# Start-up loads of an eight-core layer kernel in another order: small offset columns first, the DFT matrix and first row tiles behind the weights

## The diff under test

The three loads of bk, bv and bq into bcol go from GpSimd's queue, where they were the last of fourteen, to ACT's queue, ahead of everything, with a semaphore of their own (s_b) for which DVE's first w_add waits. ACT no longer loads ftb: SP does, once the first weight pair has landed. SP loads the first three row tiles of xp once the second pair has landed (before: the first pair). DVE waits for the five other small constants only before its copy into e127, behind the last fold.

```diff
-        CST = 128
+        CST = 80
+        s_b = sem("s_b")
...
                     if p == 0:
-                        DVE.wait_ge(s_cst, CST)
+                        DVE.wait_ge(s_b, 48)
...
+                for i, b_d in enumerate((bk_d, bv_d, bq_d)):
+                    ACT.dma_start(bcol[:, 8 * i:8 * i + 8], b_d[:, :]).then_inc(s_b, 16)
                 for p in range(3):
                     w_load(p)
-                ACT.dma_start(ftb[:, :], ft_d[:, :]).then_inc(s_ft, 16)
                 PL.dma_start(id_b[:, :], id_d[:, :]).then_inc(s_cst, 16)
                 PL.dma_start(lt_b[:, :], lt_d[:, :]).then_inc(s_cst, 16)
                 PL.dma_start(mask_f[:, :], mask_d[:, :]).then_inc(s_cst, 16)
                 PL.dma_start(wg_b[:, :], wg_d[:, :]).then_inc(s_cst, 16)
                 PL.dma_start(gbb[:, :], gb_d[:, :]).then_inc(s_cst, 16)
-                for i, b_d in enumerate((bk_d, bv_d, bq_d)):
-                    PL.dma_start(bcol[:, 8 * i:8 * i + 8], b_d[:, :]).then_inc(s_cst, 16)
...
                 SP.wait_ge(s_w[0], 32)
+                SP.dma_start(ftb[:, :], ft_d[:, :]).then_inc(s_ft, 16)
+                SP.wait_ge(s_w[1], 32)
                 for g0 in range(3):
                     sp_load(g0)
...
+                DVE.wait_ge(s_cst, CST)
                 DVE.tensor_copy(e127[:, :], id_b[:, 127:128].broadcast_to((128, 128)))
```

## What the kernel has to compute

```python
x = L0_attn_x                                  # 4 x 8192 x 1024
n = layernorm(x)
k = fft(n @ Wk.T + bk)
v = fft(n @ Wv.T + bv)
q = fft(n @ Wq.T + bq)
kv = cumsum(k * v, axis=1)
queried = kv * conj(q)
queried = queried / (1e-9 + norm(queried))
x = x + real(ifft(queried)) / sqrt(1024)
x = x + ffn(layernorm(x), w_in, w_out, w1, w2, wg, we, gb, eb)   # 8 experts, top 2 of one group
```

## Where the time went without the edit

| What | Value |
|---|---|
| Time before | 2507.74 us, median of 3 runs (2496.95 to 2515.64) |
| Profiled execution | 2500.58 us; span of its slowest core 2499.5 us, of its fastest 2446.8 us |
| Busy: PE, DVE, ACT, POOL | 2310.8 us (92%), 826.5 us (33%), 644.2 us (26%), 218.2 us (9%) |
| Chain that ended last, by engine | PE 67%, issue 13%, PEld 9%, DMA 3% |
| First fold on PE, first Gram matmul of a row tile | 46.28 us, 119.66 us from the span's start |

### One profiled run, no edit

One profiled execution on the slowest core, in us unless ns is written; L12 is line 12 of the kernel. 1 busy time (PEld: TensorE's weight loads), 2 busy tenths in 40 slices (PEclk: granted clock), 3 DMA queues, 4 the chain that ended last, 5 costly groups with the idle time before them and its releaser, 6 DMA issues.

```text
span 2499.5 us, 32580 instructions; the slowest of 8 cores (2446.8 to 2499.5 us)
## 1 busy us (share of the span) xinstructions
PE 2310.8 (92%) x11303; PEld 1071.5 (43%) x11522; DVE 826.5 (33%) x1515; ACT 644.2 (26%) x1106; POOL 218.2 (9%) x298
## 2 busy tenths in 40 slices
PE   2598999999998987999999999999999999999998
PEld 1253444444444433444444544444444444444443
DVE  3664666777772321112211111112221111111111
ACT  3651666666763211001111221111111000000000
POOL 2000000000001032000001220000000011101110
PEclk9899888999998998999999999999999999999999
DMA  6553255555546825344444664222223634453230
GB/s 182 172 188 42 73 119 114 109 112 119 119 109 108 122 54 105 103 152 101 68 76 85 200 203 136 51 57 53 51 68 103 211 103 154 164 185 117 93 107 36
DMA packets 105459, 282.64 MB, mean 113 GB/s; under 512 B 13072, under 2 KB 46352, under 8 KB 100624
## 3 DMA queue, kind: packets, MB, share of 16 engines
q0 software_dynamic: 35712, 152.43, 28.6%
q1 hardware_dynamic: 69376, 126.11, 15.0%
q10 hardware_dynamic: 144, 1.05, 0.1%
HBM read 266.79 MB, written 109.31 MB: 150 GB/s over the span
## 4 chain that ended last, share of the span: by engine, by line
PE 67%; issue 13%; PEld 9%; DMA 3%; PEldq 2%; DVE 2%; ACT 1%; DVEq 1%; another core or an unknown queue 1%; ACTq 1%; POOL 0%; SPq 0%; POOLq 0%
PE P L1183 18%; PE P L1186 17%; PE P L482 12%; PE P L1244 9%; PEld P L1488 9%; PE P L439 2%; DMA xf<-x 2%; PE P L646 2%; PE P L761 1%; PE P L307 1%; PEldq L1512 1%; DMA bcol<-bq 1%; PE P L569 1%; PE P L854 1%
## 5 line engine op out<-in xcount | busy, mean ns | idle before, releaser
L1488 PE MATMUL P<-wR,hsr 128*128 128x512 bf16 x2383 | 531.9, 383 | 29.1 <-PEq L1485 26.2
L1183 PE MATMUL P<-hiT,wir 128*128 128x512 bf16 x2009 | 486.9, 383 | 34.7 <-DVE gT L1210 22.7
L1186 PE MATMUL P<-hiT,wir 128*128 128x512 bf16 x2005 | 482.2, 380 | 2.4
L1193 ACT ACTIVATE sil<-P 128x512 bf16<-128x512 f32 x256 | 152.5, 597 | 875.4 <-PE P L1186 836.9
L1488 PEld LDWEIGHTS P<-wR,hsr 128*128 128x128 bf16 x2432 | 239.1, 99 | 321.9 <-issue 42.4
L1183 PEld LDWEIGHTS P<-hiT,wir 128*128 128x128 bf16 x2048 | 201.2, 99 | 279.0 <-issue 43.3
L1186 PEld LDWEIGHTS P<-hiT,wir 128*128 128x128 bf16 x2048 | 201.3, 98 | 244.7 <-issue 5.6
L1500 DVE SCALAR_TENSOR_TENSOR acc<-P,recs,acc 128x1024 f32<-128x1024 f32 x76 | 97.6, 1284 | 463.8 <-DVEq L1497 463.8
L1244 PE MATMUL P<-wo_b,gT 128*128 128x512 bf16 x998 | 223.8, 381 | 5.3 <-DVE gT L1210 3.9
L1210 DVE TENSOR_TENSOR gT<-sil,P 128x512 bf16<-128x512 bf16 x128 | 87.8, 688 | 374.0 <-ACT sil L1193 371.1
L1437 DVE TENSOR_TENSOR hst<-sil,P 128x512 bf16<-128x512 bf16 x128 | 88.1, 688 | 357.0 <-ACT sil L1193 357.0
(11 more groups left out here) (190 smaller groups left out, 1701.3 us busy)
## 6 DMA issues: line engine op xcount, KB each, us to landing
w_s<-w2T POOLq DMA_DIRECT2D x16, 2048.0 KB, 21.3
wR<-w_s POOLq DMA_DIRECT2D x16, 2048.0 KB, 16.7
xf<-xp SPq DMA_DIRECT2D x32, 512.0 KB, 4.6
xf<-x SPq DMA_DIRECT2D x32, 512.0 KB, 5.2
x1s<-x_sb SPq DMA_DIRECT2D x32, 512.0 KB, 6.4
x1r<-x1s SPq DMA_DIRECT2D x32, 512.0 KB, 3.8
y_s<-x1r SPq DMA_DIRECT2D x32, 512.0 KB, 2.7
hsr<-hs_s SPq DMA_DIRECT2D x32, 512.0 KB, 3.7
```

The costliest lines, as they stand in the source:

```text
L1183: PE.matmul(pa, wir[:, WS[s] + dc * 128: WS[s] + (dc + 1) * 128], rhs(dc), start=(dc == 0), stop=(dc == 7))
L1186: mi = PE.matmul(pb, wir[:, WS[s] + D + dc * 128: WS[s] + D + (dc + 1) * 128], rhs(dc), start=(dc == 0), stop=(dc == 7))
L1193: ACT.activation(sl, ab_banks(k)[0], ACTF.Silu).then_inc(sc_sil, 1)
L1488: mi = PE.matmul(P[j][:, 512 * h:512 * (h + 1)], hsr[:, s * 2048 + hc * 128: s * 2048 + (hc + 1) * 128], wR[:, SLOT[j] + hc * D + 512 * h: ...
```

## Expected

The prediction took a chain through the start-up loads, with bq's 19.21 us, as the bound: 10 to 12 us gained, 2 to 3 us given back, first fold about 9 us earlier, so 2507.7 - 9 = 2499 us, range 2489 to 2511.

## Measured

Run time went down by 0.66%.

| | Before | After |
|---|---|---|
| Time, median of 20 runs each | 2507.88 us | 2491.51 us |
| Ratio after to before, 95% interval | | 0.9934 (0.9906 to 0.9961) |
| Profiled execution: slowest core, mean of the eight spans | 2499.5, 2477.1 us | 2482.6, 2467.2 us |
| First fold on PE, mean of the cores | 46.5 us | 37.7 us |
| First Gram matmul, mean of the cores | 120.0 us | 111.6 us |

So the kernel became 0.66% faster, 16 us in the median. The last three lines are read from the traces of all eight cores: the first matmul that uses ftb, xln_all and wtk_b on each. All cores start their folds 7.4 to 9.9 us earlier, and the lead is still there when the attention begins.

A forecast was written before the change was run, and what follows sets the result against it.

The forecast's parts named there:

- the start waits for the load of bq: Start-up loads: bq, last in GpSimd's queue, takes 19.21 us, lands at 27.9 us, and only then DVE begins w_add.
- the row tiles, now behind the second pair, and DVE's statistics: Before the first fold: row tiles start later, DVE's statistics stand before the third w_add; 2 to 3 us given back.
- the fourth weight pair moves with the first w_add: Weight loads: the fourth pair is issued when the first w_add frees its slot, 32.02 us before, moving by the same.
- forecast of 37 us for the first fold: PE's first fold: expected about 9 us earlier, at 37 us, against 46.28 us before.
- the gain at the first w_add: DVE's first w_add: can begin when ACT's first sums stand, at 18 us or 2 us earlier; 10 to 12 us gained.
- the DFT matrix being out of the way of the first weights: Start-up queues: the DFT matrix no longer shares them from 1.53 us on, so ACT's first sums may stand 2 us earlier.
- one to one through PE's fixed order: PE's folds, Gram and rest run in one order, so the whole moves with the first fold, 9 us.
- forecast of 2499: Whole kernel: 2507.7 - 9 = 2499 us, 0.36% faster, range 2489 to 2511.
- a change of more than 1%: Whole kernel: faster by over 1% had chance 0.04, slower by over 1% 0.04, within 1% 0.92.

The follow-up runs named there:

- second comparison: The change as it is, again beside runs of the kernel before on the same chip, with every core's span and clock: ratio 0.9958 (0.9933 to 0.9983).

## Afterwards

### Why the prediction was right, and what it mis-sized

- Where the time was. Forecast: the start waits for the load of bq, the last small load in GpSimd's queue, before DVE can begin w_add, its sums of the weight pairs, behind which stands PE's first matmul, the first fold. This was right, and it is the main cause of the gain: the three 4 KB offset loads no longer stand behind 3 MB of weights and five small loads in GpSimd's queue. The last of them took 19.2 us from issue to landing there and 6.6 us in ACT's queue, where it was issued 6 us earlier, and the first w_add began at 15.33 us instead of 27.96. With these loads moved alone the first fold came at 38.7 us, with the full change at 37.7 and 38.7 us in two executions, before at 46.5 (means of eight cores). With the first w_add made to wait for another small load of GpSimd's queue, everything else as changed, the fold came at 45.0 us and the kernel took 1.0013 (0.9972 to 1.0054) of the time before. The loads went into another queue and ahead of the weights at once; no run separates the two.

  In the Trainium skill, DMA: Bandwidth & Descriptors, section Queues, rings and completion order says that a DMA engine takes turns between the queues that have work for it and, in its paragraph on the queues of SP and ACT, that descriptors are consumed in ring order. The trace is in line with that and doesn't prove it: small loads in ACT's queue, issued beside the first weights, landed in 2.2 to 6.6 us, and those behind the weights in GpSimd's queue took 17.5 to 19.2 us.

- What takes over. Forecast: the row tiles, now behind the second pair, and DVE's statistics give 2 to 3 us back, and the fourth weight pair moves with the first w_add. Given back were 4.2 us on the slowest cores of the two profiled executions (12.6 us at the first w_add, 8.4 at the first fold). In DVE's own row they are a wait of 3.12 us for the first row tile, which is the term that was forecast, and one of 1.23 us for ACT's sums of the fourth pair, which the forecast did not have. That pair was issued 12.6 us earlier but used only 6.1 us earlier: 13.1 us from issue to use, 6.6 before. The chain goes through it, so on this core the fold would have been as late without the wait for the row tile. The DFT matrix and three row tiles move in the same stretch, and the DMA engines are 95% busy from 14 to 30 us; that they are what makes the pair late is argued from this, and no run tests it alone. The forecast of 37 us for the first fold came out at 37.7, in part because two errors cancel: the gain at the first w_add was taken a little small (10 to 12 us for 12.6), the part given back too.

- The rest of the change. The forecast credited up to 2 us to the DFT matrix being out of the way of the first weights. The first pair was with ACT 3.0 us earlier, but with the DFT matrix and the row tiles moved alone the first fold came 0.7 us earlier, and the kernel took 0.9983 (0.9934 to 1.0032) of the time before.

- The sum. Forecast: 9 us, one to one through PE's fixed order. The lead of 8.8 us at the first fold was 8.6 us at the first projection of the attention (7.8 and 6.9 us in a second execution of the change). With DVE held back until the first fold was 12.3 us later than before, the mean span of the cores rose by 11.2 us at equal clock (a straight line of mean span against mean granted clock takes the clock out), or by 15.7 us with the steeper slope that the runs on a second chip give. So a shift of the start counts about once, and not twice. On one chip and at like clock (0.9808 and 0.9806) the change made the mean over the cores fall from 2472.0 to 2461.7 us, 10.3 us.

- The size that was off. The median moved by 16.4 us to 2491.51 us, 7.5 us under the forecast of 2499. The step from the start to the slowest of eight cores was taken one to one; in the two profiled executions the mean of the cores moved by 9.9 us and the slowest core by 16.9. A core's span goes with its granted clock (about 2 us for each 0.001 over the 13 runs of the change that were compared), and in those runs the slowest core lay anywhere from 2469.6 to 2502.1 us. A second comparison gave a ratio of 0.9958 (0.9933 to 0.9983), or about 10 us, and the first interval, 0.9906 to 0.9961, also holds 10 us at its edge. So it is not shown that the slowest core gains more than about 10 us; the surplus in the median can be scatter. Between 1 and 4 us of the mean, over what the first fold shows, have no place in the trace that was found; the slope of the clock correction is uncertain by about as much, and whether they are real stays open.

- The chance of a change of more than 1% was put at 8% in both directions together; the measured 0.66% lies within 1%.

### What to carry to other kernels

A few KB that the first step needs go ahead of the bulk loads, here in a queue that the bulk doesn't use, and the wait for them is separate from the wait for constants that are needed later. Which of the two counts, the place or the queue, was not separated. Once the wait is gone, look at what the DMA engines do in that stretch: here they went from 71% to 95% busy, so what is left to try is fewer bytes ahead of the first fold, for instance the row tiles behind the fourth weight pair; that was not tried. For a gain of about half a per cent on eight cores, compare the first instruction of each stage on every core and the mean span at like clock; the slowest core alone ranged over 32 us in 13 runs of the changed kernel, more than the gain.

### What the runs showed of the hardware

Some cores run at a granted clock of 0.81 of the full 2.4 GHz, neither of the two usual levels, for about 160 us early in the attention (161 to 162 us in the traces' clock records), and which cores do differs between executions. By the windows view of the kernel before, cores 2 and 4 (PE, PEld, DVE, ACT, POOL busy, PEclk, DMA share, GB/s):

```profile
250.00:400.00 150.00, 148.85 (x716) 70.01 (x727) 98.08 (x230) 95.40 (x166) 1.04 (x2) 0.81 0.43 96
```

```profile
250.00:400.00 150.00, 144.62 (x807) 68.72 (x820) 108.68 (x257) 106.65 (x186) 1.04 (x2) 0.99 0.49 109
```

In the same 150 us core 2 does 727 weight loads and core 4 does 820, 11% fewer, so by an estimate from these two rows it falls some 17 us behind there (150 x 93 / 820). In the profiled execution before, cores 2, 3, 6 and 7 had this stretch; after the change, cores 0 to 5; in a second execution of the change, none. In the Trainium skill, TensorE: Matmul & The Clock Gate, section Seeing it yourself, in the warning on the peak-current limiter, says that a limit takes the whole die to 13/16 of the clock; the level agrees (0.81), while here two cores of each die had it before and the other two did not, and it was gone after some 160 us.
